# The head's loads in a residual mixture-of-experts kernel: all on SyncE's queue, without a wait

### Which function is being tuned?

```python
def _L0_cond_ref(hidden_states, type_idx, expert_wi, expert_wo, share_wi, share_wo, ...):
    s0 = relu(x @ share_wi[0]) @ share_wo[0]      # the head of the kernel works on this one
    s1 = relu(x @ share_wi[1]) @ share_wo[1]
    s2 = relu(x @ share_wi[2]) @ share_wo[2]
    ...
    expert_out = out_a * wa + out_b * wb          # two selected experts
    return expert_out * g0 + s0 * g1 + s1 * g2 + s2 * g3

x = x + _L0_cond_ref(x, ...)                      # x is (2, 1024, 256) f32; wi 256x1024, wo 1024x256
x = x + _L1_cond_ref(x, ...)                      # gelu(x @ fc1_w.T + fc1_b), then fc2 and a selected expert's rows
```

### What does the change do?

The issue of the first pair of weights moves from ScalarE's queue to SyncE's, between x's first and second tile, as the same single transfer of 256 KB on the same semaphore. SyncE's wait for x's first half goes, and so does ScalarE's wait for the identity matrix, which stood ahead of its issue.

```diff
@@ -325,7 +325,9 @@
                         .then_inc(x_loaded[2 * t + h], 16)
                 if t == 0:
 
-                    sp.wait_ge(x_loaded[0], 16)
+                    w0 = stage_up[:, 0, 0:4, :].rearrange("p s c -> p (s c)")
+                    sp.dma_start(w0.rearrange("p (k n) -> p k n", k=DK),
+                                 share_wi[0][:, 0:2 * P].rearrange("(k p) n -> p k n", p=P)).then_inc(up_loaded[0], 32)
             load_pair(1, share_wi[0], share_wo[0])
             load_pair_down(0, share_wi[0], share_wo[0])
             for j in range(2, J):
@@ -1071,10 +1073,6 @@
 
             act.wait_ge(zeros_made, 1)
             act.copy(table[:, :], zeros[:, 0:1])
-            act.wait_ge(ident_made, 3)
-            w0 = stage_up[:, 0, 0:4, :].rearrange("p s c -> p (s c)")
-            act.dma_start(w0.rearrange("p (k n) -> p k n", k=DK),
-                          share_wi[0][:, 0:2 * P].rearrange("(k p) n -> p k n", p=P)).then_inc(up_loaded[0], 32)
             first_high(0)
             first_high(1)
             keep_raw(0)
```

### Where does the old version spend its time?

How to read it: one execution, slowest core, us unless ns; L and a number is a source line. 1 busy time by engine, 2 the same in 40 slices (tenths; PEclk the granted TensorE clock), 3 DMA queues, 4 the chain that set the end, 5 groups by cost and what they waited for, 6 DMA issues and landing times. The chain is left out here.

```text
span 507.5 us, 7015 instructions
## 1 busy us (share of the span) xinstructions
PE 501.8 (99%) x2305; PEld 416.7 (82%) x2305; DVE 349.8 (69%) x548; ACT 252.0 (50%) x431; POOL 211.2 (42%) x236
## 2 busy tenths in 40 slices
PE   8999999999999999999999999999999999999997
PEld 7787888888888888888888888888888888887996
DVE  3989575666566666575576566767758568997884
ACT  5655434532433454444433243355555567986742
POOL 2987034530014445544552002475776662573000
PEclk9999999999999999999999999999999999999999
DMA  7756201242322433333111013416342241000157
GB/s 243 164 153 190 84 21 43 83 81 65 73 95 76 111 124 79 107 86 98 49 57 48 0 56 112 130 58 209 124 145 64 103 149 39 0 1 1 25 103 207
DMA packets 78488, 46.35 MB, mean 91 GB/s; under 512 B 50548, under 2 KB 70004, under 8 KB 78452
## 3 DMA queue, kind: packets, MB, share of 16 engines
q1 hardware_dynamic: 78036, 45.52, 30.9%
q10 hardware_dynamic: 416, 0.39, 0.3%
HBM read 32.00 MB, written 13.89 MB: 90 GB/s over the span
## 5 line engine op out<-in xcount | busy, mean ns | idle before, releaser
L955 ACT ACTIVATE hid_hi<-up_ps 128x512 fp32r<-128x512 f32 x159 | 95.3, 600 | 130.7 <-DVE up_ps L1214 99.1
L581 POOL TENSOR_TENSOR wu_lo<-stage_up,wu_hi 128x896 fp32r<-128x896 f32 x32 | 68.1, 2129 | 195.1 <-ACT wu_hi L965 195.0
L693 PE MATMUL out_ps<-hid_hi,wd_hi 128*128 128x512 f32 x352 | 137.5, 391 | 0.1
L694 PE MATMUL out_ps<-hid_lo,wd_hi 128*128 128x512 f32 x352 | 137.0, 389 | 0.0
L695 PE MATMUL out_ps<-hid_hi,wd_lo 128*128 128x512 f32 x352 | 137.0, 389 | 0.0
L1214 DVE TENSOR_TENSOR up_ps<-up_ps,u 128x512 f32<-128x512 f32 x141 | 98.4, 698 | 54.6 <-PE up_ps L695 50.5
L693 PE MATMUL up_ps<-x_hi,wu_hi 128*128 128x512 f32 x329 | 129.0, 392 | 0.5 <-DVE hid_lo L1225 0.2
L694 PE MATMUL up_ps<-x_lo,wu_hi 128*128 128x512 f32 x329 | 128.2, 390 | 0.0
L695 PE MATMUL up_ps<-x_hi,wu_lo 128*128 128x512 f32 x329 | 128.1, 389 | 0.0
L1222 DVE SCALAR_TENSOR_TENSOR hid_lo<-up_ps,hid_hi 128x512 fp32r<-128x512 f32 x159 | 108.6, 683 | 23.8 <-ACT hid_hi L955 23.8
L693 PEld LDWEIGHTS out_ps<-hid_hi,wd_hi 128*128 128x128 f32 x352 | 66.1, 188 | 14.3 <-POOL wd_lo L587 0.5
(11 more groups left out here) (140 smaller groups left out, 421.8 us busy)
## 6 DMA issues: line engine op xcount, KB each, us to landing
held_share<-spill SPq DMA_DIRECT2D x12, 512.0 KB, 2.8
stage_up<-in_L_cond_expert_wi_dram SPq DMA_DIRECT2D x32, 128.0 KB, 2.7
stage_dn<-in_L_cond_expert_wo_dram SPq DMA_DIRECT2D x16, 256.0 KB, 3.2
stage_dn<-in_L_cond_share_wo_dram SPq DMA_DIRECT2D x12, 256.0 KB, 4.8
back<-held_share SPq DMA_DIRECT2D x12, 256.0 KB, 3.6
stage_up<-in_L_cond_share_wi_dram SPq DMA_DIRECT2D x22, 128.0 KB, 3.8
spill<-held_share SPq DMA_DIRECT2D x6, 256.0 KB, 3.7
mix<-in_x_dram SPq DMA_DIRECT2D x4, 256.0 KB, 3.3
```

What stands on the lines that cost most here:

```text
L581: pool.tensor_tensor(wu_lo[:, j, :, :], stage_up[:, j, 1:8, :], wu_hi[:, j, :, :].bitcast(f32), ALU.subtract).then_inc(wu_ready, 1)
L693: pe.matmul(ps, hi_w, hi_m, start=start, stop=False, skip_group_check=True)
L694: pe.matmul(ps, hi_w, lo_m, start=False, stop=False, skip_group_check=True)
L955: act.activation(dst, src, ACT.Relu).then_inc(hi_done, 1)
```

### How fast was the old version?

| what | value |
|---|---|
| time, median of 3 runs | 509.18 us (509.11 to 509.4) |
| time of the profiled execution | 509.37 us |
| its span in the profile | 507.5 us |
| TensorE matmul (PE), busy | 501.8 us, 99% |
| VectorE (DVE), busy | 349.8 us, 69% |
| ScalarE (ACT), busy | 252.0 us, 50% |
| GpSimd (POOL), busy | 211.2 us, 42% |
| DMA queue of SyncE (q1), share of 16 engines | 30.9% |
| DMA queue of ScalarE (q10), share of 16 engines | 0.3%, 0.39 MB |

### Faster or slower?

The kernel needs nearly the same time, 0.27% more.

The changed kernel took 510.71 us in the median of 22 runs (509.77 to 512.46), against 509.52 us for the kernel before in as many (508.94 to 512.14). The ratio is 1.0027, with a 95% interval from 1.002 to 1.0035: the change costs about 1.4 us. The changed kernel's executions form two groups: thirteen with a mean granted TensorE clock of 0.999 or more and a median of 510.20 us, and nine with 0.996 to 0.997 and a median of 511.94 us. The profiled one, 511.97 us, is of the second group.

A forecast was written before the change was run, and what follows sets the result against it. The first weights' landing was taken to bound TensorE's first product, with no slack afterwards. Landing 0.7 us earlier was to take 0.7 us off 509.18 us, giving 508.45 us, range 507.8 to 509.2 us.

The forecast's parts named there:

- the hole in the DMA rate: Head, slice from 3.75 to 4.38 us: the rate falls to 128 GB/s, and the change was to fill this.
- all 768 KB pass in order: Head: x's 512 KB, then the first weights, begun at 1.9 us at about 350 GB/s, through near 4.3 us.
- The 0.7 us that the prediction adds for completion: Head: roughly 0.7 us from the last bytes near 4.3 us to the weights' landing near 5.1 us.
- TensorE has no slack behind the head: After the first 13 us TensorE waits 0.4 us in all, so head gains or losses reach the end nearly whole.
- The weights, and not x, end the wait for the first product: Head: the first weights' cast ends at 6.23 us, half a microsecond behind x's first cast, near 5.7 us.
- the second tile and the second pair bound nothing: Head: x's second tile and the second pair of weights come forward too, but bound nothing.
- The other side: Head: weights last in one queue, crowded by the following tile, land at 6.3 us; 509.7 us; slower by over 0.2%: 0.08.

### Why was the prediction wrong?

The prediction had the first weights land 0.7 us earlier and the kernel 0.7 us faster, at 508.45 us. They landed 1.2 us later, and the kernel took 510.71 us where it had taken 509.52 us.

**The main cause.** Without SyncE's wait for x's first half, x's second tile was issued 1.3 us sooner (2.36 instead of 3.62 us), and its 512 KB moved while the first weights were still coming in. The cast of the weights started at 7.01 instead of 5.80 us and TensorE's first product at 7.59 instead of 6.37 us. Two runs show that it was the wait and not the queue. With the weights on SyncE's queue and the wait put back, the cast started at 5.63 us and the time was that of the kernel before (ratio 0.9995, interval 0.9986 to 1.0004). With the weights left on ScalarE's queue and only the wait removed, the cast started at 8.09 us and the kernel took 512.83 us (ratio 1.0058).

The last of these runs shows the crowding itself, since there the weights have a queue of their own, q10. Their first packets moved after 3.6 us, as in the kernel before. Then, from 4.2 to 4.8 us, and from 7.2 to 7.8 us:

```profile
q1 hardware_dynamic: 58, 0.06, 48.8%
q10 hardware_dynamic: 39, 0.04, 20.8%
...
q10 hardware_dynamic: 10, 0.01, 4.0%
```

From 4.2 to 4.8 us the weights moved 39 packets beside 58 others, where the kernel before moved 126 of theirs, and their last ten only after 7.2 us, where the kernel before was through by 5.5 us. On one queue the packets can't be told apart, but the bytes can be counted. Up to 5.5 us, with the wait put back, and then with only x's second tile let through behind the weights:

```profile
DMA packets 906, 0.88 MB, mean 160 GB/s; under 512 B 48, under 2 KB 906, under 8 KB 906
...
DMA packets 906, 0.88 MB, mean 160 GB/s; under 512 B 47, under 2 KB 906, under 8 KB 906
```

Both had moved 0.88 MB, more than x's first tile and the weights together (0.79 MB); yet the cast of the weights started at 5.63 us in the first and at 6.63 us in the second. So between these two it is not the rate that makes the weights late: part of x's second tile went ahead of their last packets. That is inferred from the counts, not seen packet by packet.

**The step that failed** is the reading of the hole in the DMA rate, 128 GB/s from 3.75 to 4.38 us. The prediction took it for time that the wait left empty, to be filled once the wait was gone, and let all 768 KB pass in order, at 350 GB/s, by 4.3 us (its own figures give about 4.15 us). But the hole was the first weights' own transfer, which starts slowly. The packets of the kernel before by queue, from 3.6 to 4.2 and from 4.2 to 4.8 us (packets, MB, share of 16 engines; q10 holds only the first weights), could have told it:

```profile
DMA packets 91, 0.08 MB, mean 135 GB/s; under 512 B 12, under 2 KB 91, under 8 KB 91
...
q10 hardware_dynamic: 54, 0.06, 61.5%
q1 hardware_dynamic: 37, 0.03, 13.1%
...
DMA packets 127, 0.13 MB, mean 212 GB/s; under 512 B 3, under 2 KB 127, under 8 KB 127
...
q10 hardware_dynamic: 126, 0.13, 63.7%
q1 hardware_dynamic: 1, 0.00, 0.5%
```

From 4.2 to 4.8 us the weights had the engines to themselves: 126 of their 272 packets, and one of all others. The wait bought that. After the change the same stretch moved less than half as much in the profiled execution, with more queued:

```profile
DMA packets 54, 0.05 MB, mean 85 GB/s; under 512 B 4, under 2 KB 54, under 8 KB 54
```

How low it falls differs between executions: with the same loads and four products of zeros it was 160 GB/s there.

So 768 KB (0.79 MB) had not passed by 4.3 us in either kernel, but at 5.1 us before the change and at 5.5 us after it, and not in order. The 0.7 us that the prediction adds for completion stands in no row: in the kernel before, the last packets of the weights moved before 5.5 us, about 0.3 us ahead of the cast.

**What held.** TensorE has no slack behind the head, so what the head loses reaches the end: the profiled execution lost 2.64 us by its first product into the output banks, and 2.7 us in all. The weights, and not x, end the wait for the first product, before and after. (The row before the change names ScalarE's x_hi, because its second cast ended last, at 6.25 us; but the first product waits only for the first of the two, near 5.77 us, and for the weights' cast, which ended at 6.23 us.) It also held that the second tile and the second pair bound nothing. But x's first tile came a little later (ScalarE's casts at 5.35 instead of 5.18 us), and the second pair did not come forward: GpSimd's first sum of the second pair started at 9.26 us against 9.04 us, though that pair was issued 1.2 us sooner (3.30 against 4.54 us).

**The other side** was named rightly, the weights crowded by the tile that follows, but its price (a landing at 6.3 us, 509.7 us in all) was too low and its chance of 0.08 far too small.

**What was not thought of** is TensorE's clock. Its longer idle stretch ahead of the first product, 1.73 us instead of 0.78 us, was followed by a granted clock of 0.50 from 8.8 to 12.0 us, which took another 1.42 us in the profiled execution. Nine of 22 executions had the lower mean clock, with a median of 511.94 against 510.20 us for the others: 1.74 us in 9 of 22, or 0.7 us in the mean, about half of the measured loss of 1.4 us. The late first product is left as the other half: the thirteen executions at full clock have a median 0.68 us above the kernel before. With more products of zeros in that stretch this group was gone: 23 executions of two such kernels (eight products and four, in place of one) reached 511.45 us at most, with a mean clock of 0.999 or more, where the nine took 511.68 us or more. In the same two rounds the lower mean clock was there in five of six executions with only the wait removed, and in one of four with the second pair held until the first weights had landed; their profiled executions have idle stretches of 2.98 and 1.13 us there. With four zeros the profiled execution had its first product 0.96 us late and a span 1.0 us longer, at a ratio of 1.0018 (1.001 to 1.0027). Not every long execution is of this kind: single ones of the kernel before took 511.22 and 511.37 us in these rounds at a mean clock of 0.999, and why stays open.

The Trainium skill, in "DMA: Bandwidth & Descriptors", section "Rules for kernel authors", says that spreading transfers over several issuing engines does not help bandwidth, since they all run on the same 16 DMA engines and interleave. The runs agree: moving the weights between the two queues with the wait kept changed nothing (0.9995), and without the wait the kernel with two queues was the slower one (512.83 against 510.71 us).

The Trainium skill, in "TensorE: Matmul & The Clock Gate", section "Part 1: The HAM clock gate", gives 1.2 GHz as the level of an idle engine and 2.4 GHz as that of a busy one. The trace agrees in that the 0.50 came after an idle stretch.

### What carries over to other kernels?

A wait on the issuing engine can be worth its time as a gap: it keeps bulk transfers away from a small one that everything waits for. Before such a wait is removed, look up in the DMA rows, by queue, who moves while it lasts; a dip in the rate is not free room if the bytes in it are the ones that the first product needs. And where TensorE waits longer at the head, price the wait twice: once as itself, and once as the lower clock that may follow it.

### What did the runs show of the hardware?

More queued transfers did not raise the rate while the first weights moved. From 3.6 to 4.8 us the mean was 173 GB/s in the kernel before and 211 GB/s with the weights on SyncE's queue and the wait put back. With x's second tile let through behind the weights it was 169 GB/s, with everything let through 146 GB/s in the changed kernel and 154 GB/s with four products of zeros. In the lowest part, 85 GB/s from 4.2 to 4.8 us in the changed kernel, the DMA share was 50.4%. So the weights were not late because the engines were full. What slows the engines in that stretch is not shown by any run here, and stays open.

The clock column has to be read beside durations. In the run where the second pair was held until the first weights had landed, it shows 1.00 throughout the head, while the first pair of 128x512 products took 1.19 us and the next 1.05 us, as in stretches at 0.50 (1.20 and 1.05 us in the changed kernel) and not as at 1.00 (0.70 us). There the record of the lower level seems to be missing.
